# Reordered hand-over from attention to experts in a one-core decoder layer: projection and values moved, one gate/up block split, indirect DMAs spread out, two weight loads issued earlier

## What was changed

1. SyncE issues `load_down(first, 0)` and the gate/up load of slot 1 right behind the stores of batch 13; before, they stood behind the four loads of entries and behind the wait for the maxima of batch 15.
2. GpSimd issues the indirect DMAs of the last batches and first slots one at a time, each held until a given `exp` of ScalarE or gate/up block of TensorE is done; before, they stood in groups of four.
3. In `before_last` (scores of batch 14 beside those of batch 15), TensorE does the second part of the output projection of batch 13 before the first scores of batch 15, and the values of head pairs 6 and 7 behind `h_max(15)`. ScalarE's last copy of values goes behind its DMA of the maxima.
4. In `last_attention`, the gate/up block (0, f = 0) is done in two halves, at g = 4 and g = 6; the block f = 1, which stood at g = 6, is done in slot 0, ahead of the ranks of batch 14.

```diff
@@ sync
             iteration(14, 0, 7, True, True, True, False, False)
+            load_down(first, 0)
+            second = expert(1)
+            load_gate_up(second, 1)
             sp.wait_ge(row_sb, STREAMS)
             for j in range(STREAMS):
                 entries_at(STREAMS + j, j)
             sp.wait_ge(max_stacked[1], 16 * (B // 2))
-            load_down(first, 0)
-            for j in range(1, STREAMS):
+            load_down(second, 1)
+            for j in range(2, STREAMS):
@@ gpsimd
-            for j in range(STREAMS):
-                gather(j, j)
+            def behind_exps(g):
+                pool.wait_ge(exp_sb, 16 * (B - 1) + 2 * g)
+            def behind_gates(s, f):
+                pool.wait_ge(gu_ps, FP * s + f + 1)
+            gather(0, 0)
+            behind_exps(1)
+            gather(1, 1)
             out_rest(B - 2)
-            scatter(B - 3, 1, B // 2 - 1)
+            scatter_first(B - 3, 1, B // 2 - 1)
+            behind_exps(4)
+            scatter_part(1, 1)
             rsqrt_tail(B - 2)
+            behind_exps(6)
+            scatter_part(1, 2)
+            gather(2, 2)
+            behind_exps(8)
+            scatter_part(1, 3)
+            gather(3, 3)
...
                 if s == 1:
-                    scatter(B - 2, 0, B // 2 - 1)
+                    scatter_first(B - 2, 0, B // 2 - 1)
+                    behind_gates(1, 0)
+                    scatter_part(0, 1)
                     out_rest(B - 1)
                 if s == 2:
+                    scatter_part(0, 2)
                     rsqrt_tail(B - 1)
+                    behind_gates(2, 2)
+                    scatter_part(0, 3)
...
                 if s == 4:
                     results(1)
+                    behind_gates(4, 1)
+                    results(2)
                 if s == 5:
-                    results(2)
                     results(3)
                 if s == 6:
-                    scatter(B - 1, 1, B // 2)
+                    scatter_first(B - 1, 1, B // 2)
+                    behind_gates(6, 2)
+                    scatter_part(1, 1)
                     results(4)
                 if s == 7:
+                    scatter_part(1, 2)
+                    behind_gates(7, 1)
+                    scatter_part(1, 3)
                     results(5)
-                    results(6)
                 gather(s + STREAMS, s % STREAMS)
+            results(6)
             results(7)
@@ scalar, before_last and behind it
                 t_gate(b - 1)
-                h_out(b, p, 3)
                 h_max(b + 1)
...
             nc.scalar.dma_start(q_stack[MAX_ROW:MAX_ROW + 2, 1], nmax_t[:]).then_inc(max_stacked[1], 16)
+            h_out(B - 2, 0, 3)
@@ tensor, before_last
                 h_scores_t(b, p, 1, 1)
+                t_fc_rest(b - 1)
                 h_scores(b + 1, q, h + p, 0, 2)
                 h_values(b, p, 0)
-                t_fc_rest(b - 1)
...
                 h_scores_t(b, p, 7, 1)
-                h_values(b, p, 6)
                 h_scores(b + 1, q, h + p, 13, 14)
                 h_scores(b + 1, q, h + p, 14, 15)
-                h_values(b, p, 7)
                 h_scores(b + 1, q, h + p, 15, 16)
                 h_max(b + 1)
+                h_values(b, p, 6)
+                h_values(b, p, 7)
@@ tensor, slot
-                    if not isinstance(s, int) or s > 0 or f > 1:
+                    if not isinstance(s, int) or s > 0 or f > 0:
                         gate_up(s, j, f)
@@ tensor, last_attention
                     if g == 4:
...
-                        gate_up(0, 0, 0)
+                        gate_up(0, 0, 0, 0, 2)
...
                     if g == 6:
-                        gate_up(0, 0, 1)
+                        gate_up(0, 0, 0, 2, 4)
```

More of the change, by code:

```diff
@@ L2264, in rows_transposed, with gate_up @@
                 o.then_inc(rt_ps, 1)
-            def gate_up(s, j, f):
-                if not isinstance(s, int) or s > 0:
+            def gate_up(s, j, f, first=0, end=4):
+                if first > 0:
+                    pass
+                elif not isinstance(s, int) or s > 0:
                     pe.wait_ge(act_sb, FP * (s - 1) + f + 1)
@@ L2276, in gate_up @@
                 products = [(c, w, r) for c in range(NC) for w, r in ((HI, rows_hi), (HI, rows_lo), (LO, rows_hi))]
-                for part in range(4):
+                for part in range(first, end):
                     half, tile_ = part // 2, 2 * f + part % 2
@@ L2282, in gate_up @@
                                              r[:, j % 2, c], start=(i == 0), stop=(i == len(products) - 1))
-                o.then_inc(gu_ps, 1)
+                if end == 4:
+                    o.then_inc(gu_ps, 1)
             def down(s, j, g, f):
```

## The program it belongs to

```python
x = x + attn(layernorm(x), W_qk, W_v, alibi_slope)              # causal, one head
x = x + xattn(layernorm(x), ctx, ctx, mask, wq, wk, wv, wfc)    # 16 heads
y = layernorm(x)
gate_probs = softmax(y @ w_gate); top 2, renormalised
gu = einsum('bsd,edh->ebsh', y, w_gate_up); g, u = split(gu, 2)
x = x + einsum('bse,ebsd->bsd', gate_probs, einsum('ebsf,efd->ebsd', silu(g) * u, w_down))
```

## The kernel as it stood

| | before |
|---|---|
| time, median of 3 runs | 1108.55 us (1107.75 to 1108.63) |
| the profiled execution: its time / its span | 1107.69 us / 1105.7 us |
| TensorE (PE) busy | 1044.2 us, 94% |
| VectorE (DVE) / ScalarE (ACT) / GpSimd (POOL) busy | 666.4 / 654.7 / 522.9 us |
| chain that ended last, share of PE | 83% |

### Profiler output for the unedited kernel

One profiled execution on the slowest core, in us unless ns is written; L12 is line 12 of the kernel. 1 busy time (PEld: TensorE's weight loads), 2 busy tenths in 40 slices (PEclk: granted clock), 3 DMA queues, 4 the chain that ended last, 5 costly groups with the idle time before them and its releaser, 6 DMA issues.

```text
span 1105.7 us, 36848 instructions
## 1 busy us (share of the span) xinstructions
PE 1044.2 (94%) x12742; PEld 885.6 (80%) x12742; DVE 666.4 (60%) x2153; ACT 654.7 (59%) x1439; POOL 522.9 (47%) x563
## 2 busy tenths in 40 slices
PE   3799999999999999879999999999999999999996
PEld 2457677777777766547899999999999999999996
DVE  5667788888888887854564444444444444444443
ACT  6588788888888988755433434443444344344332
POOL 4756677777777777432243232323333333322322
PEclk9899999999999999989999999999999999999998
DMA  5654566666666663386222451294121221238211
GB/s 180 236 197 156 137 181 181 180 181 181 181 181 181 182 183 107 107 297 225 45 36 41 143 147 33 38 382 131 29 38 29 32 35 29 34 101 297 43 29 20
DMA packets 91943, 142.76 MB, mean 129 GB/s; under 512 B 21232, under 2 KB 69808, under 8 KB 88560
## 3 DMA queue, kind: packets, MB, share of 16 engines
q1 hardware_dynamic: 76062, 122.96, 35.5%
q0 software_dynamic: 15808, 19.09, 10.5%
q10 hardware_dynamic: 18, 0.01, 0.0%
HBM read 268.13 MB, written 43.47 MB: 282 GB/s over the span
## 4 chain that ended last, share of the span: by engine, by line
PE 83%; DVE 6%; ACT 3%; SPq 3%; issue 2%; DMA 2%; POOL 1%; DVEq 0%; ACTq 0%; POOLq 0%
PE front L2281 17%; PE t_ring L2281 17%; PE s_ring L2299 8%; PE pv L2299 8%; PE pv L1996 5%; PE s_ring L1963 5%; PE t_ring L1981 5%; PE front L1838 4%; PE s_ring L1825 2%; PE front L1896 2%; PE front L1847 2%; PE tail L1847 2%; DVE nmax L1258 2%; PE tail L1825 1%; PE front L1825 1%
## 5 line engine op out<-in xcount | busy, mean ns | idle before, releaser
L787 POOL DMA_INDIRECT out<-y_sb,place_i x71 | 112.6, 1587 | 318.4 <-DVE y_sb L1735 125.4
L2281 PE MATMUL front<-rows_hi,wgu_sb 128*128 128x128 f16 x2272 | 213.5, 219 | 1.6 <-DVE rows_lo L1710 1.6
L2281 PE MATMUL t_ring<-rows_hi,wgu_sb 128*128 128x128 f16 x2272 | 214.7, 220 | 0.0
L1258 DVE TENSOR_REDUCE nmax<-s_ring 128x2 f32<-128x512 f32 x256 | 167.4, 682 | 54.9 <-PE s_ring L1963 53.7
L2281 PE MATMUL t_ring<-rows_lo,wgu_sb 128*128 128x128 f16 x1136 | 198.7, 220 | 0.0
L2281 PE MATMUL front<-rows_lo,wgu_sb 128*128 128x128 f16 x1136 | 197.6, 219 | 0.0
L2281 PEld LDWEIGHTS front<-rows_hi,wgu_sb 128*128 128x128 f16 x2272 | 180.5, 98 | 4.1 <-DVE rows_lo L1710 2.1
L2281 PEld LDWEIGHTS t_ring<-rows_hi,wgu_sb 128*128 128x128 f16 x2272 | 181.4, 98 | 1.6
L928 ACT ACTIVATE probs_t<-t_ring,mask_bias 128x512 f32<-128x512 f32 x256 | 167.3, 706 | 23.5 <-PE t_ring L1981 21.5
L1118 ACT ACTIVATE silu_g<-t_ring 128x256 f32<-128x256 f32 x142 | 54.6, 385 | 167.7 <-PE t_ring L2281 167.7
L1766 DVE SCALAR_TENSOR_TENSOR act_t<-t_ring,silu_g 128x256 f32<-128x256 f32 x142 | 60.3, 424 | 152.1 <-ACT silu_g L1118 152.1
(11 more groups left out here) (248 smaller groups left out, 2103.4 us busy)
## 6 DMA issues: line engine op xcount, KB each, us to landing
wgu_sb<-gu_split SPq DMA_DIRECT2D x71, 2048.0 KB
wd_sb<-down_split SPq DMA_DIRECT2D x71, 1024.0 KB
w_piece<-in_w_gu SPq DMA_DIRECT2D x32, 512.0 KB, 6.4
gu_split<-w_halves SPq DMA_DIRECT2D x32, 512.0 KB, 3.8
w_piece<-in_w_down SPq DMA_DIRECT2D x16, 512.0 KB, 7.7
down_split<-w_halves SPq DMA_DIRECT2D x16, 512.0 KB, 5.2
x_in<-in_x SPq DMA_DIRECT2D x16, 256.0 KB
ctx_in<-in_ctx_t_in SPq DMA_DIRECT2D x16, 256.0 KB
```

The source lines that it names most:

```text
L787: nc.gpsimd.indirect_dma_start(out=out, out_offset=bass.IndirectOffsetOnAxis(ap=place_i[:, j:j + 1], axis=0), in_=y_sb[:, j], in_offset=No ...
L1258: nc.vector.tensor_reduce(nmax[:, n // HJ, :, n % HJ], s_ring[n % 2][:].rearrange("p (r k) -> p r k", r=2), AX.X, ALU.max, negate=True).th ...
L2281: o = nc.tensor.matmul(gu_ring[f][:, part * SLOT:(part + 1) * SLOT], wgu_sb[j][:, w, at:at + P], r[:, j % 2, c], start=(i == 0), stop=(i = ...
```

## A guess before measuring

TensorE was taken to bound the kernel, with time to give only in the hand-over. 1108.55 + 0.5 (loads) - 2.3 (split) - 0.3 (indirect DMAs) gave about 1106.4 us, 8 in 10 between 1103.3 and 1109.6.

## Measured

Change in run time: +0.23%.

| | before | after |
|---|---|---|
| time, median of 27 runs each | 1107.05 us (1104.09 to 1109.45) | 1109.9 us (1107.03 to 1112.7) |
| ratio to before, 95% interval | | 1.0023 (1.0015 to 1.0031): slower by 0.23% |
| span of the profiled execution | 1105.7 us | 1106.8 us |
| TensorE busy | 1044.2 us, 94% | 1042.1 us, 94% |

A forecast was written before the change was run, and what follows sets the result against it.

The forecast's parts named there:

- 0.5 us lost: DMA of the maxima of batch 15: 3 MB of weights now run beside it in place of three gathers; 0.5 us lost.
- 2.6 us gained: Hand-over to the experts: 2.3 us from block f = 1 filling the wait for `chosen`, 0.3 us from spreading the indirect DMAs.
- The 10 us: Moved 3 MB of weights: some 10 us at 307 GB/s, from about 474 us past the maxima DMA's issue at 480.62.
- the strongest way to the other side: 8 KB DMA of the maxima caught behind bulk weights: 7 us in place of 3.15, clock low longer, end about 1111 us.
- the chance given to a slower kernel: Whole kernel: slower 0.15, against 0.38 for within 0.2% and 0.47 for faster by over 0.2%.
- The gain of loading sooner: Weight loads of the first slots: the weights were not waited for, so loading them sooner gains nothing by itself.
- The split of the gate/up block: Block f = 1 fills the wait for `chosen`: 2.47 to about 1.1 us, about 1 us of slow clock back; 2.3 us gained.
- The moved values: Maxima of batch 15: VectorE's reductions (2.76 us) set when they are ready; moving the values fills idle time, hardly advances anything.
- The spread-out indirect DMAs: Normalisation of batch 14: spreading takes GpSimd's group out of its way, worth some 0.3 us; later stalls stay.
- The bound: TensorE bounds the kernel, almost always busy in the slots, so only the hand-over has time to give.

## Review

### Why the prediction was wrong

Forecast were 0.5 us lost and 2.6 us gained: 1106.4 us, 2.1 us below the 1108.55 us measured for the old kernel until then. The changed kernel took 1109.9 us, 2.9 us more than the old one timed beside it. Both sides of the sum were too small: the early loads cost about 8 us, the other parts gave about 6.

**The main cause.** The change issues 3 MB of weights 4 to 6 us before the 8 KB DMA that carries the row maxima of the last batch (batch 15), on which all scores of the last attention wait. That DMA then took 9.49 us from issue in place of 3.15. TensorE waited 5.73 us for it in place of 1.59 and its granted clock was 0.50, the lower of its two levels (1.2 GHz, not 2.4), from 480 to 492 us, through the wait and the first scores behind it, after 6 us in which it had worked 3.2 (474 to 480 us). From the transposes of the maxima to the first gate/up matmul of the experts it was 22.17 us in place of 15.86. With the loads alone moved in the old kernel it became 0.73% slower (0.54 to 0.93), about 8 us; with the loads alone put back the changed kernel was 0.56% faster than the old one (0.40 to 0.71), about 6 us. The loads' cost less the gain of the rest is 0.17%, which fits the measured 0.23% (0.15 to 0.31) within the intervals.

**The step that failed.** The prediction saw that the weights would still be moving when the maxima are sent, reckoned 10 us for the 3 MB, and yet put the loss at 0.5 us without a reason, as if the small DMA would slip in between. It doesn't. With 1 MB of the moved loads ahead it took 5.32 us, with 3 MB 9.49 us, 2.1 us for each MB, close to the time that the bytes take. The 10 us were also counted from the end of the stores at 474 us, which would end them at 484; but 2 MB of gate/up weights issued before the stores were still moving, and the engines were full until 488 us, with some 3.9 MB moved after the maxima had been issued. The term should have been what was left of the weights when the maxima were sent, and the slow clock behind so long a wait on top: 6 to 8 us, not 0.5. The prediction had this case as the strongest way to the other side (the DMA at 7 us, the end at 1111 us). Its mechanism is the one that came, and the chance given to a slower kernel (0.15) was too low. That its time also fits (1108.55 us times 1.0023 is 1111.1 us) is luck in part: it has some 4.6 us more lost than the forecast, where the runs show 7 to 8 us more, and the gain of the other parts, 6 us in place of 2.6, made up for it.

The Trainium skill, on the page "DMA: Bandwidth & Descriptors", section "Queues, rings and completion order", says that a DMA engine takes turns between its queues packet by packet. By that rule alone the few packets of the maxima would not wait for the whole load. The trace agrees only in part: the 18 packets of the maxima, on a queue of their own, did move between the weights, spread over 482 to 488 us, but the first came 3.6 us after the issue and the DMA took 9.49 us; the measurement decides. The same section says that the write that signals completion lands only after earlier writes of that DMA engine, those of other queues too; that could add to the delay, and no run here separates it, nor the four 1 KB loads of entries that SyncE issues between the weights and the maxima. Why the packets start so late stays open; that the weights ahead cause it is shown.

**The gain of loading sooner was nil, as predicted.** In neither profile does TensorE wait for weights, so there was nothing to weigh against the delay.

**The split of the gate/up block: right.** One block of 24 gate/up matmuls was moved out of the last attention to fill the wait for the chosen experts. Predicted: the wait for the chosen experts falls from 2.47 to about 1.1 us and the clock stays up, 2.3 us in all. In the changed kernel it was 1.02 us and the clock 1.00 behind it in place of 0.72. In a kernel with this part alone the two stretches of the profile that it touches are 2.9 us shorter, while the runs give 0.10% (1.1 us, interval from 2.4 us faster to none). That profile had lost 1.9 us to a fall of the clock before the part came into play, so the size is confirmed by these stretches only.

**The moved values: half right.** The values of the last two head pairs of batch 14 were moved behind the maxima of batch 15. The prediction held that VectorE's reductions and not the values set when the maxima are ready; indeed the stretch from TensorE's earlier wait of 1.71 us for the reductions to the transposes of the maxima only went from 9.53 us (470.26 to 479.79) to 9.25 us (468.34 to 477.59). The step to "so they gain hardly anything" failed: moved into the DMA's wait, they keep TensorE at work there. With values and projection moved beside the split, the clock was 1.00 from 479 to 490 us and the stretch from the transposes to the first gate/up matmul 14.43 us, against 15.72 with the split alone, where the clock was 0.51 from 484 to 490 us. That is 1.3 us. In the changed kernel with the loads put back the clock did fall to 0.50 from 480 to 482 us, but was back at 1.00 from 484 us on, and the stretch was 14.59 us. The time with values, projection and split moved was 0.39% below the old kernel against 0.10%; how much of that larger difference is the fall of the clock named above, no run separates. The moved projection has no share that a profile shows: from the transposes of the maxima of batch 14 to that wait of 1.71 us it is 14.86 us in both kernels.

**The spread-out indirect DMAs: the mechanism right, the rest open.** Predicted were 0.3 us, by GpSimd's group of four no longer standing ahead of the normalisation of batch 14. VectorE's wait for GpSimd there was 1.30 us in the old kernel and 0.60 us in the changed one. With the split and the moved values but the group left as it was, the wait was 1.31 us and the stretch from the first gate/up matmul to the ranks of batch 14 within each expert 9.57 us, against 9.31 us in the changed kernel: 0.3 us, as predicted, by one profile of each. With the spread and the split the kernel was 0.34% faster (0.20 to 0.49) than the old one, against 0.10% (0.22 faster to 0.02 slower) with the split alone. The profile shows 0.5 us of it in the hand-over, where the clock rises earlier. The rest is open: the intervals nearly touch, the profile of the split alone holds the fall of the clock of 1.9 us, and no experiment took this part alone.

**The bound was right.** The prediction held that TensorE bounds the slots and that only the hand-over has time to give. Only the hand-over moved: from 510 to 1080 us TensorE is busy 566.88 us before and 566.90 us after.

### What to carry to other kernels

Before a bulk load is issued earlier, look for the small DMA that the critical path sends next, and count all bytes still in flight at its issue, those of earlier loads too: here each further MB ahead cost it about 2.1 us. If nobody waits for the bulk load, leave it behind the small DMA. Work that must be done anyway is best put into the wait for such a DMA, even if it doesn't bring the DMA forward: here that shortened the stretch behind the maxima by 1.3 us, with TensorE's clock at 1.00 in place of 0.51 for the work that follows (one profile of each).

### What the runs showed of the hardware that was not expected

- A DMA of 8 KB issued by ScalarE lands after bulk loads issued by SyncE before it: 3.15 us with none of the moved loads ahead, 5.32 us with 1 MB, 9.49 and 10.19 us with 3 MB. Its packets are counted on a queue of their own, and still, behind 3 MB, none moves in the first 3.5 us and the last only when the bulk is nearly through. Gathers made no such difference (2.64 and 3.15 us with four, 2.88 us with one).
- The clock of TensorE is not the same from one execution to another of nearly the same program. In two profiles it stood at 0.89 on average over 464 to 479 us where the others have 1.00. It fell there at 468 to 470 us, after TensorE had worked 0.3 to 0.5 us of the 2 us from 466 to 468; but in the changed kernel, which has the same order of work on TensorE as one of the two, it stayed at 1.00 after 0.63 us of these 2. In one of them, with the loads put back, the stretch between the maxima of batch 14 and batch 15 took 25.67 us in place of 24.11. In the other, with the split alone, it took 26.29 us where the kernel before took 24.39. One fall of the clock is thus worth 1.6 to 1.9 us, more than some of the parts tested here, and single profiles should be read by stretches with this in mind.
